# Four and five gathered tiles in turn in the first layer of a four-layer graph network

### Which function is being tuned?

```python
def _L0_gnn_ref(x, edge_index, edge_probs, weight, self_loop_weight):
    src = edge_index[0]
    dst = edge_index[1]
    messages = x[src] * edge_probs[:, None] * weight
    out = jax.ops.segment_sum(messages, dst, num_segments=N_NODES)
    out = out + x * self_loop_weight
    return jnp.clip(x + out, 0.0, 1.0)
...
x = _layernorm(x + _L0_gnn_ref(x, edge_index, edge_weight, ...), axis=-1)
x = _layernorm(x + _L1_gnn_ref(x, edge_index, ...), axis=-1)
x = _layernorm(x + _L2_gnn_ref(x, src, dst, edge_type_8, ...), axis=-1)
x = _layernorm(x + _L3_gnn_ref(x, edge_attr_16, ..., src, dst, edge_type_90), axis=-1)
```

### Which lines change?

Layer 0 gathers 4 tiles in the batches of q = 0, as before, and 5 in those of q = 1. TensorE picks 9 and 8, where it picked 9 and 9. The store writes the lookups of the tiles that were picked: 9 and 8 tiles a batch, at the places where layers 2 and 3 look for them, where it wrote 9 each time. The counts of layers 2 and 3 stay.

```diff
-BY_DMA = {0: (4, 4), 2: (4, 5), 3: (6, 6)}
+BY_DMA = {0: (4, 5), 2: (4, 5), 3: (6, 6)}
 PICKS = {n: [T - k for k in by_slot] for n, by_slot in BY_DMA.items()}
...
                 n = PICKS[0][q]
                 sp.wait_ge(lookup_ready[0], b + 1)
-                sp.dma_start(kept(b, 0, KEPT), lookup[:, q, :, (n - KEPT) * P:n * P]).then_inc(lookup_saved[q], 16)
+                sp.dma_start(kept(b, KEPT - n, KEPT), lookup[:, q, :, 0:n * P]).then_inc(lookup_saved[q], 16)
```

### What does the profiler show before the change?

One profiled execution on the slowest core, in us unless ns is written; L12 is line 12 of the kernel. 1 busy time (PEld: TensorE's weight loads), 2 busy tenths in 40 slices (PEclk: granted clock), 3 DMA queues, 4 the chain that ended last, 5 costly groups with the idle time before them and its releaser, 6 DMA issues.

```text
span 1667.2 us, 76861 instructions
## 1 busy us (share of the span) xinstructions
PE 1511.0 (91%) x32038; PEld 1336.8 (80%) x32038; DVE 1294.3 (78%) x2307; ACT 479.1 (29%) x1315; POOL 904.5 (54%) x910
## 2 busy tenths in 40 slices
PE   3999999999888887999999999866899999999995
PEld 3899989998765556889999999742788888888884
DVE  8689989997799994556566566445799999999997
ACT  0122222222388883133333333233011111111111
POOL 1466766676000000577777777400777777777773
PEclk9999999999699997899999999855899999999997
DMA  4889989997100006678777777339566656565651
GB/s 143 306 305 316 323 281 316 320 322 272 29 0 0 0 0 76 168 221 236 220 229 229 222 234 225 84 139 398 154 193 177 200 173 202 174 196 180 195 182 41
DMA packets 206377, 320.20 MB, mean 192 GB/s; under 512 B 44673, under 2 KB 186241, under 8 KB 198145
## 3 DMA queue, kind: packets, MB, share of 16 engines
q1 hardware_dynamic: 176086, 311.87, 56.2%
q0 software_dynamic: 28768, 7.61, 5.0%
q10 hardware_dynamic: 1482, 0.15, 0.1%
HBM read 207.42 MB, written 112.12 MB: 192 GB/s over the span
## 4 chain that ended last, share of the span: by engine, by line
PE 55%; DVE 19%; DMA 14%; issue 8%; DVEq 1%; POOL 1%; ACT 1%; SPq 1%; ACTq 0%; POOLq 0%
PE psum L1432 37%; DVE room L975 7%; DMA rows<-rows,row_ring 5%; DMA wide_room<-edge_codes 5%; PE psum L1445 3%; PE psum L1400 3%; DVE msg L1118 2%; PE psum L1477 2%; PE psum L1463 2%; DMA rows<-attr 2%; DVE band_room L1112 1%; PE psum L1460 1%; PE psum L1605 1%; DMA rows<-in_x,row_ring 1%; POOL rows L586 1%
## 5 line engine op out<-in xcount | busy, mean ns | idle before, releaser
L586 POOL DMA_INDIRECT rows<-rows,row_ring x651 | 652.5, 1002 | 569.4 <-issue 292.3
L1432 PE MATMUL psum<-xparts,room 128*128 128x80 bf16 x22785 | 873.3, 204 | 14.9 <-issue 5.9
L1432 PEld LDWEIGHTS psum<-xparts,room 128*128 128x128 bf16 x22785 | 842.3, 101 | 41.4 <-issue 37.4
L586 POOL DMA_INDIRECT rows<-in_x,row_ring x248 | 244.2, 985 | 167.6 <-issue 92.3
L1051 DVE TENSOR_TENSOR masked<-psum,in_group 128x720 f32<-128x720 f32 (+2 forms) x186 | 155.8, 838 | 169.6 <-PE psum L1432 159.9
L975 DVE TENSOR_TENSOR room<-catT,src_codes 128x1792 bf16<-128x1792 f16 x124 | 161.9, 1345 | 8.5 <-issue 8.1
L725 ACT CAST room<-psum 128x1000 bf16<-128x1000 f32 x186 | 157.8, 888 | 36.1 <-PE psum L1555 36.1
L1030 DVE TENSOR_SCALAR room<-room,block_code 128x1152 bf16<-128x1152 f16 x310 | 161.1, 523 | 6.9 <-DMA room<-edge_codes 5.8
L1445 PE MATMUL psum<-wrel_parts,wide_room 90*128 90x256 bf16 x1302 | 154.2, 275 | 0.0
L1445 PEld LDWEIGHTS psum<-wrel_parts,wide_room 90*128 90x128 bf16 x1302 | 122.7, 98 | 25.8 <-issue 11.7
L1555 PE MATMUL psum<-room 128*128 128x200 bf16 x806 | 105.4, 256 | 37.5 <-ACT room L725 25.1
(11 more groups left out here) (192 smaller groups left out, 1340.3 us busy)
## 6 DMA issues: line engine op xcount, KB each, us to landing
pick_one_hots<-room SPq DMA_DIRECT2D x62, 1440.0 KB
room<-pick_one_hots SPq DMA_DIRECT2D x62, 1120.0 KB
room<-pick_one_hots SPq DMA_DIRECT2D x62, 800.0 KB
room<-pick_one_hots SPq DMA_DIRECT2D x31, 640.0 KB
rows<-attr SPq DMA_DIRECT2D x25, 765.0 KB, 8.3
room<-edge_codes SPq DMA_DIRECT2D x62, 288.0 KB
room<-pick_one_hots SPq DMA_DIRECT2D x31, 480.0 KB
wide_room<-edge_codes SPq DMA_DIRECT2D x62, 224.0 KB
```

The source lines that it names most:

```text
L586: nc.gpsimd.indirect_dma_start(rows[:, q, t, 0:width], None, table_of(layer), bass.IndirectOffsetOnAxis(row_ring[:, q, t:t + 1], 0)).then_ ...
L1432: last = nc.tensor.matmul(picked_rows(layer, q)[:, t, :], one_hots[:, q, j, t * P:(t + 1) * P], xparts[:, j, k, :], start=j == 0 and k == ...
```

### How long did it take before?

| | before |
|---|---|
| median of three executions | 1669.32 us |
| profiled execution, its own time | 1669.17 us |
| its span | 1667.2 us |
| TensorE matmul busy | 1511.0 us (91%) |
| VectorE busy | 1294.3 us (78%) |
| GpSimd busy | 904.5 us (54%) |
| ScalarE busy | 479.1 us (29%) |
| layer 0 gathers (GpSimd) | 248, 985 ns each |
| picking matmuls of all layers | 22785, 873.3 us |

### What did the forecast say?

GpSimd was to become the first layer's bound at 11.6 to 12.0 us a pair, 0.35 to 0.75 us more over about 25 pairs: 9 to 19 us, taken as 11, giving 1680 us, between 1667 and 1692.

### Faster or slower?

New time over old: 1.017, so slower.

The kernel became slower: 1696.09 us (four executions, 1688.42 to 1702.87) against 1669.14 us before, a ratio of 1.017 with a 95% interval of 1.0145 to 1.0195, so 27 us more. That is outside the forecast range, whose upper end was 1692 us. The profiled execution took 1688.42 us, the lowest of the four; its span is 1686.3 us.

A forecast was written before the change was run, and what follows sets the result against it.

The forecast's parts named there:

- TensorE gives 17 us: First layer: 15 fewer picking matmuls in every second batch save TensorE 0.56 us a pair, 17 us over 31 pairs.
- A gather holds GpSimd for 1.29 us, nine for 11.6 us: First layer: a gather is 0.987 us of work plus a 0.30 us gap; nine a pair exceed the present 11.25 us.
- the figures for the third layer: Third layer, already gathering 4 and 5: 141 gathers take 200 us, 12.8 us for nine.
- 11.6 to 12.0 us a pair, and the slow stretches hide the rest: First layer, GpSimd-bound: 0.35 to 0.75 us more a pair over about 25 steady pairs; slower pairs should hide the gather.
- The rows must land with under 1 us to spare: First layer: a five-gather batch's rows must land before the multiply that frees their buffer, with under 1 us to spare.
- The rival: Extra gather hides in slow stretches, rows land sooner, half of TensorE's 17 us kept: 1661 us; faster by over 0.5%: chance 0.1.

### Why the prediction missed: the right engine, too small a sum

The forecast was 1680 us, 1667 to 1692, slower with a chance of 0.58; the measured time was 1696.09 us. The direction and the mechanism held, the size did not.

**The main cause.** The change gives GpSimd a ninth indirect gather per pair of batches in the first layer, which has 31 pairs, and GpSimd's issue of gathers becomes the slowest stage. With the lookup stores left out in both kernels, so that the DMA engines are nearly idle (share 0.23), the changed kernel, with nine gathers, took 1678.17 us and the one before, with eight, 1649.21 us, 27.4 to 29.0 us apart (the lower figure against the kernel before that was run beside each); the first one's GpSimd issued 93 gathers in 125 us with only its usual 0.30 us between two, while TensorE had waits, and the second one's TensorE was busy for all 125 us. The other half of the change, the shorter picks, made the kernel 12.3 us faster when it stood alone. The extra gather alone, into a buffer that nobody reads, made the kernel before 40.4 us slower, of which up to 10.2 us are a wait of the edit itself.

**TensorE gives 17 us.** The prediction took 0.56 us a pair off TensorE's 11.25. The shorter picks alone, without the fifth gather, gave 12.3 us (1655.40 against 1667.73 us). The sign was right, the size 5 us too large; the edge codes that VectorE makes the lookups from came late 34 times instead of 9, which may be the reason.

**A gather holds GpSimd for 1.29 us, nine for 11.6 us.** This term was too small. In the kernel after, a gather took 1.02 us on average plus the 0.30 us gap, 1.32 us, or 11.9 us for nine; with the stores left out it was 1.35 us, 12.1 us. The 0.987 us used were the mean of a stretch of 83 us in which every batch had the same rhythm: GpSimd's first gather started at a fixed moment after VectorE's multiply. In the trace of after the gathers start elsewhere against VectorE's work, and 25% of those between 100 and 400 us last over 1.1 us, against 4% before. It isn't the lost slack alone that lengthens them: with eight gathers a pair and the stores left out GpSimd had slack, and its gathers took 1.045 us on average between 275 and 400 us. The forecast had a sign of this in the figures for the third layer, which it cited for its rate: there 141 gathers kept GpSimd busy for 153.5 of 200 us, 1.09 us each. The Trainium skill, "SBUF — State Buffer", section "SBUF: two separate sides", says that GpSimd and some VectorE operations exclude each other from a pair of ports for a whole instruction, and that GpSimd then can't write the descriptors of a DMA. The trace fits that: between 100 and 400 us of after, the 79 gathers that started while VectorE was making a lookup took 1.10 us on average and up to 1.97, the 47 that started with VectorE idle 0.944 us. No run here separated the ports from other reasons.

**11.6 to 12.0 us a pair, and the slow stretches hide the rest.** This step failed. The first layer ran at 12.56 us a pair against 11.70, 0.86 us more, on average over all 31 pairs. The forecast compared the nine gathers with the 11.25 us of the steady stretch, added the difference for 25 pairs only, and put the remaining, slower pairs at nothing, as they would hide the gather. Even with 12.0 us for nine gathers that sum gives 0.75 us for 25 pairs, 19 us, where 27 were measured. The stops did not hide it, and there were more of them: waits of the multiply for rows went from 4 (9.7 us) to 12 (42.9 us). Between two of them TensorE does run at the hoped-for rate, one pair from 315.9 to 326.6 us, while GpSimd falls behind; then a gather is finished 0.9 us or more behind the issue of a store, its rows land some 5 us later, and VectorE's multiply and TensorE stop for 4 us. At the end GpSimd itself waits some 2 us for the buffer, once in some 37.5 us, that is in three pairs (302.1, 339.5 and 377.1 us). This lost GpSimd time is what comes on top: 12.0 us a pair of issue (27 gathers and their gaps, 35.9 us by 3) and 0.6 us of waiting.

**The rows must land with under 1 us to spare.** Named in the forecast as a limit, but not priced. The slack was 1.5 to 5 us in most batches and was lost all at once, since landings come in bursts between the stores. That such waits are the shape of the loss rather than its source is shown by the pair of runs without stores (27 to 29 us for the same change). The run whose fifth gather nobody awaits fits it: 1700.95 us, or 1692 with the 9.1 us that its edit made GpSimd wait taken off.

**The rival.** Half of TensorE's 17 us kept, at 1661 us, needed a GpSimd that could follow; no run with nine gathers came near it, 1678.17 us with the stores left out being the lowest.

### What carries over to other kernels?

When work moves from a full engine to one at 70%, compare the times per round and not the shares: GpSimd had 58 busy us in 83, but with the 0.30 us gap behind each gather eight of them took 10.3 of a pair's 11.25 us; some 0.9 us were free, it was asked for 1.3, and the round was to become 0.56 us shorter besides. Price the moved operation at a range of its durations, from several stretches and layers, and not at the mean of one calm stretch: here that mean was 0.99 us, and the gathers took 1.02 to 1.05 once the rhythm changed. Where landings come in bursts, a small lasting shortage shows as a few long stops (mostly of some 4 us, with the stores) and otherwise as many short ones (some 0.7 us, without them); the sum is about the same, and it does not hide in the stops that are already there.

### What did the runs show of the hardware?

The packets of indirect gathers hardly moved while a large store and the code loads were on the 16 DMA engines: none in 4.3 us with three gathers issued, then 128 within 1 us. The Trainium skill, "DMA: Bandwidth & Descriptors", section "Queues, rings and completion order", says that each DMA engine goes round between the queue rows that have work, packet by packet, and that a packet may hold up to 64 descriptors. This trace neither bears that out nor settles it: no turn of the gathers shows in 712 packets of the profile, some 44 for each of the 16 engines, but whether a packet of the profile is a whole packet in the page's sense, no run here tells. The gathers behaved as if they stood behind the transfers that were issued ahead of them. Whether all their descriptors had reached the DMA engines by then, no run here tells. With the stores left out, the last gather of a batch landed, in nearly all batches, 0.9 to 2.3 us after GpSimd was done with it; with them it was 1 to 3 us in most batches and some 5 us where it was done 0.9 us or more behind the issue of a store.

Behind each of the nine stops of over 3.5 us in layer 0 of after TensorE's granted clock stood at 0.50 for some us; before two of them (the ones that ended at 110.2 and 148.7 us) it had fallen already. The stretches of one us after the stop that ended at 340.29 us, in the kernel after:

```profile
341.00:342.00 1.00, 1.00 (x31) 1.00 (x27) 1.00 (x2) 0.39 (x2) 0.90 (x1) 0.84 0.12 25
342.00:343.00 1.00, 1.00 (x19) 1.00 (x17) 1.00 (x3) 0.00 (x0) 0.79 (x1) 0.50 1.01 385
```

TensorE had stood for 3.63 us; after more than one us of work at 1.00 (2.4 GHz) the granted clock was 0.50 (1.2 GHz) for three stretches in a row, and TensorE did 19 matmuls in each. The 120 picking matmuls behind the like stop at 303 us took 6.04 us, where 4.46 is their usual time, so that stop cost TensorE 1.6 us more than it lasted. In the kernel after with the stores left out TensorE's waits were about 0.7 us each from 275 to 400 us (19 of them, 12.9 us in all), and the clock stayed at 1.00.
